# Eight-core fused cross-attention: batch 0 projected before its keys are turned, and another order of products in the last batch

## The diff under test

In batch 0, VectorE sums m_v and writes the low half of the turned x before it takes the moments of the keys, and the low half of M_v comes after the copies of m. TensorE does both projections first, then turns the keys and folds half of M_1, then both scores, and the spread of the bias row follows them. ScalarE and VectorE follow in the same order. In the last batch the layer-1 projection of the batch before is taken out of the loop and cut into two parts, which stand on either side of the turn of o_hat, tile 0; the scores of that projection stand after the product of o, tile 0, with fc_W in place of before it. The product of c with Wvo takes attention "a" ahead of the wait for "v". Near the end the product of row tile 1 of the batch before is cut in high and low passes around the mix, and the two tiles of the last output are done one after the other in place of interleaved. The number of passes is unchanged.

```diff
@@ -382,10 +382,10 @@
                                        stop=c == chunks - 1 and (h, g) == last)
                 return mm
 
-            def project(bank, k, source, passes=PASSES, parts=range(NC)):
+            def project(bank, k, source, passes=PASSES, parts=range(NC), first=0):
 
                 for j in parts:
-                    at = (j - parts[0]) * L
+                    at = first + (j - parts[0]) * L
                     mm = product3(bank[:, at:at + L], lambda h, c: M[k][:, h, c, j * P:(j + 1) * P],
                                   lambda g, c: source[:, g, c, :], ND, passes)
                 return mm
@@ -422,9 +422,9 @@
             def turned_keys(tile):
                 return [tile[:, t, c * P:(c + 1) * P] for c in range(NC) for t in range(NK)]
 
-            def attention_out(bank, t):
-
-                for k in "av":
+            def attention_out(bank, t, attentions="av"):
+
+                for k in attentions:
                     for c in range(NC):
                         for h, g in ((HI, HI), (HI, LO), (LO, HI)):
                             mm = pe.matmul(bank[:, :], cT[k][:, h, c, t * P:(t + 1) * P], Wvo[k][:, g, c, :],
@@ -559,18 +559,18 @@
 
             project(F1, "a", xT).then_inc(s["q_a_done"], 1)
             pe.wait_ge(s["M_split"], 2 * ND)
-            turn_keys(0)
             pe.wait_ge(s["m_copied"], 2)
             project(F2, "v", xT).then_inc(s["q_v_done"], 1)
+            turn_keys(0)
+            fold_M_half(2, "1", 0)
             pe.wait_ge(s["q_a_split"], 1)
             pe.wait_ge(s["kT_a_split"], 1)
             scores(A2, "a", kT["a"]).then_inc(s["s_a_done"], 1)
-            fold_M_half(2, "1", 0)
-            pe.wait_ge(s["O_split"], 2)
-            fold_row("v", row_part)
             pe.wait_ge(s["q_v_split"], 1)
             pe.wait_ge(s["kT_v_split"], 1)
             scores(A0, "v", kT["v"]).then_inc(s["s_v_done"], 1)
+            pe.wait_ge(s["O_split"], 2)
+            fold_row("v", row_part)
             fold_M_half(2, "1", 1)
             pe.wait_ge(s["probs_a"], 1)
             turn(A1, turned_probs("a")).then_inc(s["pT_a_done"], 1)
@@ -665,12 +665,12 @@
                 pe.wait_ge(s["rows_v_split"], a + 1)
                 pe.wait_ge(s["pT_v_split"], a + 1)
                 mix(A1, "v", rows_split["v"]).then_inc(s["c_v_done"], 1)
+                if i == LAST:
+                    break
                 if "F" in stages:
                     pe.wait_ge(s["yT0_split"], f + 1)
                     pe.wait_ge(s["yT1_split"], f + 1)
                     project(F1, "1", yT).then_inc(s["q_1_done"], 1)
-                if i == LAST:
-                    break
                 pe.wait_ge(s["c_a_split"], a + 1)
                 pe.wait_ge(s["c_v_split"], a + 1)
                 attention_out(A2, 0).then_inc(s["attn0_done"], 1)
@@ -687,16 +687,18 @@
 
 
             g, z, f = LAST - 1, LAST - 1, LAST
+            keys, key_rows, mixed = layer_keys(f)
             pe.wait_ge(s["c_a_split"], f + 1)
+            attention_out(A2, 0, "a")
             pe.wait_ge(s["c_v_split"], f + 1)
-            attention_out(A2, 0).then_inc(s["attn0_done"], 1)
+            attention_out(A2, 0, "v").then_inc(s["attn0_done"], 1)
             attention_out(A1, 1).then_inc(s["attn1_done"], 1)
-            pe.wait_ge(s["q_1_split"], g + 1)
-            pe.wait_ge(s["kT_1_split"], g + 1)
-            scores(F2, "1", kT["1"], [0])
+            pe.wait_ge(s["yT0_split"], g + 1)
+            pe.wait_ge(s["yT1_split"], g + 1)
+            project(F1, "1", yT, PASSES, [0])
             pe.wait_ge(s["o_hat_ready"], NT * f + 1)
             turn(A0, turned_rows(o_hat, 0)).then_inc(s["oT0_done"], 1)
-            scores(F2, "1", kT["1"], [1], K).then_inc(s["s_1_done"], 1)
+            project(F1, "1", yT, PASSES, [1], L).then_inc(s["q_1_done"], 1)
             pe.wait_ge(s["oT0_high"], f + 1)
             pe.wait_ge(s["z0_ready"], z)
             product_rows(N0, oT, 0, Wfc, ND, HIGH_LEFT)
@@ -705,13 +707,16 @@
             turn(A2, turned_rows(o_hat, 1)).then_inc(s["oT1_done"], 1)
             pe.wait_ge(s["oT0_split"], f + 1)
             product_rows(N0, oT, 0, Wfc, ND, LOW_LEFT).then_inc(s["fc0_done"], 1)
+            pe.wait_ge(s["q_1_split"], g + 1)
+            pe.wait_ge(s["kT_1_split"], g + 1)
+            scores(F2, "1", kT["1"]).then_inc(s["s_1_done"], 1)
             pe.wait_ge(s["oT1_high"], f + 1)
             pe.wait_ge(s["z1_ready"], z)
             product_rows(N1, oT, 1, Wfc, ND, HIGH_LEFT)
+            pe.wait_ge(s["y0_ready"], f + 1)
+            turn(A0, turned_rows(layer_rows(f), 0)).then_inc(s["yT0_done"], 1)
             pe.wait_ge(s["oT1_split"], f + 1)
             product_rows(N1, oT, 1, Wfc, ND, LOW_LEFT).then_inc(s["fc1_done"], 1)
-            pe.wait_ge(s["y0_ready"], f + 1)
-            turn(A0, turned_rows(layer_rows(f), 0)).then_inc(s["yT0_done"], 1)
             pe.wait_ge(s["exp_1"], g + 1)
             turn(F0, turned_probs("1")).then_inc(s["pT_1_done"], 1)
             pe.wait_ge(s["o1_ready"], f + 1)
@@ -730,7 +735,6 @@
             pe.wait_ge(s["pT_1_split"], g + 1)
             mix(F2, "1", rows_split["1"], LOW_RIGHT, [0])
             mix(F2, "1", rows_split["1"], PASSES, [1], L).then_inc(s["c_1_done"], 1)
-            keys, key_rows, mixed = layer_keys(f)
             pe.wait_ge(s["q_1_high"], f + NC)
             pe.wait_ge(s["kT_1_split"], f + 1)
             scores(F1, "1", keys, [0], passes=HIGH_LEFT)
@@ -739,11 +743,13 @@
             scores(N0, "1", keys, [1]).then_inc(s["s_1_done"], 1)
             pe.wait_ge(s["c_1_high"], z + 1)
             product_rows(A0, cT["1"], 0, Wvo["1"], NC, HIGH_LEFT)
-            for t, bank in ((0, F0), (1, N1)):
-                pe.wait_ge(s["exp_1"], f + 1 + t)
-                turn(bank, turned_probs("1", [t])).then_inc(s["pT_1_done"], 1)
+            pe.wait_ge(s["exp_1"], f + 1)
+            turn(F0, turned_probs("1", [0])).then_inc(s["pT_1_done"], 1)
             pe.wait_ge(s["c_1_split"], z + 1)
             product_rows(A0, cT["1"], 0, Wvo["1"], NC, LOW_LEFT).then_inc(s["z0_done"], 1)
+            pe.wait_ge(s["exp_1"], f + 2)
+            turn(N1, turned_probs("1", [1])).then_inc(s["pT_1_done"], 1)
+            product_rows(A1, cT["1"], 1, Wvo["1"], NC, HIGH_LEFT)
             c_banks = (F2, A2)
             pe.wait_ge(s["rows_1_split"], f + 1)
             pe.wait_ge(s["pT_1_high"], f + NT)
@@ -752,13 +758,12 @@
             pe.wait_ge(s["pT_1_split"], f + NT)
             for j, bank in enumerate(c_banks):
                 mix(bank, "1", key_rows, LOW_RIGHT, [j]).then_inc(s["c_1_done"], 1)
-            product_rows(A1, cT["1"], 1, Wvo["1"], NC).then_inc(s["z1_done"], 1)
+            product_rows(A1, cT["1"], 1, Wvo["1"], NC, LOW_LEFT).then_inc(s["z1_done"], 1)
             pe.wait_ge(s["c_1_high"], f + NC)
-            for t, bank in ((0, F1), (1, N0)):
-                product_rows(bank, mixed, t, Wvo["1"], NC, HIGH_LEFT)
+            product_rows(F1, mixed, 0, Wvo["1"], NC, HIGH_LEFT)
             pe.wait_ge(s["c_1_split"], f + NC)
-            for t, bank in ((0, F1), (1, N0)):
-                product_rows(bank, mixed, t, Wvo["1"], NC, LOW_LEFT).then_inc(s[f"z{t}_done"], 1)
+            product_rows(F1, mixed, 0, Wvo["1"], NC, LOW_LEFT).then_inc(s["z0_done"], 1)
+            product_rows(N0, mixed, 1, Wvo["1"], NC).then_inc(s["z1_done"], 1)
 
         @block.scalar
         def _(act):
@@ -902,15 +907,15 @@
 
             fold_v_was_read(act)
             high_q("a", F1, 1)
+            high_q("v", F2, 1)
             high_keys(0)
             high_rows("a", a_hat, 1)
             high_rows("v", v_hat, 1)
-            high_q("v", F2, 1)
             scale_fc_rows()
             exponentials("a", A2, 1)
             weigh("a", 1)
+            copy_M(0)
             copy_row(bias_attn, row_bank["v"], 1)
-            copy_M(0)
             exponentials("v", A0, 1)
             weigh("v", 1)
             high(flat(pT["a"], HI), A1[:, :], "pT_a", 1)
@@ -982,7 +987,6 @@
 
             g, z, f = LAST - 1, LAST - 1, LAST
             keys, key_rows, mixed = layer_keys(f)
-            high_q("1", F1, g + 1)
             act.wait_ge(s["ctx1_loaded"], 16 * (f + 1))
             act.wait_ge(s["c_a_done"], f + 1)
             act.copy(flat(key_rows, HI), rows_of(ctx1_in)).then_inc(s["rows_1_high"], 1)
@@ -992,8 +996,9 @@
             normalise_o(f, 0)
             high(in_tile(oT, HI, row_tile(0)), in_bank(A0, row_tile(0), ND), "oT0", f + 1)
             normalise_o(f, 1)
+            high_q("1", F1, g + 1)
+            high(in_tile(oT, HI, row_tile(1)), in_bank(A2, row_tile(1), ND), "oT1", f + 1)
             exponentials("1", F2, g + 1)
-            high(in_tile(oT, HI, row_tile(1)), in_bank(A2, row_tile(1), ND), "oT1", f + 1)
             high(in_tile(yT, HI, row_tile(0)), in_bank(A0, row_tile(0), ND), "yT0", f + 1)
             high(flat(pT["1"], HI), F0[:, :], "pT_1", g + 1)
```

(29 more changed lines are left out.)

## The computation

```python
# x: (32,256,512), ctx_512: (32,256,256), fside: (32,256,256), all f32
def cma(x1, x2, ...):                      # layer 0, once with ctx ("a"), once with fside ("v")
    q = ln(x1) @ Wq + bq
    k = ln(x2) @ Wk + bk
    v = ln(x2) @ Wv + bv
    attn = softmax(q @ k.T * 512 ** -0.5)
    return (attn @ v) @ Wo + bo
o = cma(x, ctx_512) + cma(x, fside) + x
y = ln(o) @ fc_W + fc_b + o
# layer 1 ("1"), keys and values from ctx_512 without a layer norm
Q, K, V = y @ Wq + bq, ctx_512 @ Wk + bk, ctx_512 @ Wv + bv
out = y + (softmax(Q @ K.T * 512 ** -0.5) @ V) @ Wo + bo
```

## The kernel as it stood

| | before |
|---|---|
| time, median of 2 runs (lowest to highest) | 212.52 us (211.98 to 213.06) |
| time of the profiled execution | 212.17 us |
| its span, slowest core (core 2) | 209.9 us |
| spans of all eight cores | 207.7 to 209.9 us |
| busy share on core 2: TensorE matmul / VectorE / ScalarE / GpSimd | 96% / 68% / 48% / 52% |
| share of the chain that ended last: TensorE / VectorE | 83% / 11% |
| mean granted TensorE clock, cores 2, 3, 4 | 0.989, 0.992, 0.989 |
| the same, cores 0, 1, 5, 6, 7 | 1.000 each |

### Its profile

How to read it: one execution, slowest core, us unless ns; L and a number is a source line. 1 busy time by engine, 2 the same in 40 slices (tenths; PEclk the granted TensorE clock), 3 DMA queues, 4 the chain that set the end, 5 groups by cost and what they waited for, 6 DMA issues and landing times.

```text
span 209.9 us, 3717 instructions; the slowest of 8 cores (207.7 to 209.9 us)
## 1 busy us (share of the span) xinstructions
PE 202.4 (96%) x1348; PEld 179.7 (86%) x1348; DVE 143.0 (68%) x358; ACT 100.2 (48%) x216; POOL 109.2 (52%) x124
## 2 busy tenths in 40 slices
PE   8999999899999999999999999999999999979993
PEld 8774899899999789889989998998999898758881
DVE  0259779763737997698579688757838576757662
ACT  2037924957587424836405744621573353433520
POOL 4022075999590999689244398704639204480400
PEclk9999999979999999999999999999999999999998
DMA  6999999700030042301500302210001400000013
GB/s 128 326 271 362 305 321 331 257 13 2 5 100 3 0 100 86 118 0 47 153 3 0 99 8 96 58 46 2 0 0 53 125 25 3 0 0 0 0 53 150
DMA packets 9819, 19.15 MB, mean 91 GB/s; under 512 B 837, under 2 KB 4933, under 8 KB 9802
## 3 DMA queue, kind: packets, MB, share of 16 engines
q1 hardware_dynamic: 9802, 18.92, 28.8%
HBM read 16.82 MB, written 2.10 MB: 90 GB/s over the span
## 4 chain that ended last, share of the span: by engine, by line
PE 83%; DVE 11%; issue 2%; ACT 2%; DVEq 1%; POOL 0%; POOLq 0%
PE bank L381 46%; PE bank L461 17%; PE bank L402 9%; PE bank L430 7%; PE bank L542 2%; DVE t_Wfc L1215 1%; DVE t_m_raw L1159 1%; PE bank L509 1%; DVE t_m_part_v L1191 1%; DVE bank L1180 1%; PE bank L536 1%; ACT t_probs L800 1%; DVE t_exp_bias L1055 1%; DVE t_top L1044 1%; DVE t_o_stats L1115 1%
## 5 line engine op out<-in xcount | busy, mean ns | idle before, releaser
L381 PE MATMUL bank<-t_Wfc,t_oT 128*128 128x512 f32 x96 | 23.7, 399 | 1.1 <-ACT t_oT L768 1.1
L461 PE MATMUL bank<-t_raw_qk 128*128 128x128 f32 (+2 forms) x160 | 23.2, 304 | 0.0
L461 PEld LDWEIGHTS bank<-t_raw_qk 128*128 128x128 f32 x160 | 21.4, 197 | 1.9 <-issue 0.8
L381 PEld LDWEIGHTS bank<-t_Wfc,t_oT 128*128 128x128 f32 x96 | 17.6, 188 | 5.6 <-ACT t_oT L768 1.8
L461 PE MATMUL bank<-t_raw_vo 128*128 128x128 f32 (+1 forms) x144 | 22.2, 311 | 0.0
L461 PEld LDWEIGHTS bank<-t_raw_vo 128*128 128x128 f32 x144 | 17.7, 192 | 3.7 <-issue 3.7
L1417 POOL TENSOR_TENSOR t_rstd<-t_var,t_power 128x6 f32<-128x6 f32 (+2 forms) x5 | 5.9, 1183 | 19.6 <-DVE t_var L1105 19.6
L1499 POOL TENSOR_TENSOR t_row_part<-t_row_part,t_row_slots 128x512 f32<-128x512 f32 x8 | 10.2, 1277 | 10.3 <-ACT t_row_slots L813 9.8
L1479 POOL TENSOR_TENSOR t_y<-t_y,t_bias 128x512 f32<-128x512 f32 x6 | 7.6, 1286 | 14.5 <-DVE t_shift L1074 14.5
L381 PE MATMUL bank<-t_xT,t_M_a 128*128 128x256 f32 x96 | 13.2, 299 | 0.0
L430 PE MATMUL bank<-t_Wvo_a,t_cT_a 128*128 128x512 f32 x48 | 13.0, 405 | 0.0
(11 more groups left out here) (223 smaller groups left out, 494.5 us busy)
## 6 DMA issues: line engine op xcount, KB each, us to landing
t_x_in<-x SPq DMA_DIRECT2D x4, 512.0 KB, 4.2
t_ctx_in<-ctx SPq DMA_DIRECT2D x8, 256.0 KB, 3.1
t_raw_qk<-qk_a SPq DMA_DIRECT2D x4, 384.0 KB, 5.8
t_raw_vo<-vo_a SPq DMA_DIRECT2D x2, 768.0 KB, 9.9
t_raw_qk<-qk_v SPq DMA_DIRECT2D x2, 768.0 KB, 13.0
t_raw_vo<-vo_v SPq DMA_DIRECT2D x2, 768.0 KB, 18.2
t_raw_qk<-qk SPq DMA_DIRECT2D x2, 768.0 KB, 18.7
t_raw_vo<-vo SPq DMA_DIRECT2D x2, 768.0 KB, 17.2
```

Source lines behind the costliest of these rows:

```text
L381: mm = pe.matmul(out, left(h, c), right(g, c), start=c == 0 and (h, g) == (HI, HI), stop=c == chunks - 1 and (h, g) == last)
L461: mm = pe.matmul(out[:, at:end], left(e), right(e)[:, at:end], start=e == 0, stop=e == NE - 1)
```

## Expected

TensorE, busy 96% of the span, was taken as the bound. Last batch -1.95 us plus batch 0 +1.0 us net gave about -1.0 us; with a chance of -4, the forecast was 211.0 us, range 208.6 to 212.8.

## Measured

Slower: a run takes 0.96% more time than it did.

The changed kernel is slower. Its median is 214.22 us (11 runs, 213.63 to 214.62 us but for one of 236.22) against 211.98 us for the kernel before (10 runs of the same comparison, 211.74 to 213.06), a ratio of 1.0096 with a 95% interval of 1.0079 to 1.0113: about 2.0 us, or 2.2 us between the medians.

What follows compares the result with a forecast made beforehand.

Steps and rivals of the forecast that it cites:

- The idle of 0.76 us before the small products of m goes: Batch 0, before the projections: TensorE's 0.76 us wait for the low half of turned x goes, with the keys' moments later.
- The fallen clock after it may go (1.36 us): Batch 0, right after that idle: TensorE's granted clock of 0.66 over 4 us, costing 1.36 us, may go too.
- Batch 0 loses 1.0 us net: Batch 0: later scores "a" delay the softmaxes and the VectorE chain to the low half of xT; 1.0 us lost net.
- The 2.8 us itself: Batch 0 on TensorE: scores "a", behind both projections and a fold, come some 2.8 us later.
- The last batch brings 1.95 us: Last batch: filled waits and an earlier output tile bring 2.35 us, less 0.4 us of new waits.
- The filled wait for oT: Last batch: pieces of the projection and the scores fill TensorE's 1.15 us wait for oT.
- the earlier of the last two additions: Very end: one of two output tiles, both added after TensorE stopped (1.41 us), is done earlier, gaining 0.7 us.
- the 0.4 us allowed for them: Last batch: some new waits, put at 0.4 us and taken off the 2.35 us gain.
- The strongest other way: VectorE chain slips 2.8 us, TensorE's clock falls again (1.4 us), last batch brings 1.95: 214.8 us; no separate chance given.

## Review

### Why the prediction was wrong

The prediction was 211.0 us, with a small gain as the likeliest case and 212.8 us as the upper bound; the kernel took 214.22 us. The main cause of the loss is the place of the keys' moments on VectorE. Moved behind the sum of m_v (2.04 us and 0.2 us for its last step) and the low half of turned x (1.28 us), they end 3.7 us later (38.3 against 34.7 us, mean of eight cores), and GpSimd, which normalises the keys with them and only then goes on with the sums of the bias rows, ends those sums that much later. ScalarE scales the rows of fc behind those sums and ahead of the softmax of "a", and TensorE spreads the bias row behind them too. Added to the changed last batch, with the old order of TensorE and ScalarE in batch 0, the late moments cost 3.9 us of the mean span of a core (over the cores with a mean granted clock above 0.97; the low half of M_v was late too, but TensorE did not wait for it); with these two consumers of the sums moved behind the softmax of "a" and the scores of "v", they cost 0.8 us. Both figures include falls of TensorE's clock, which came on every core with the two waits and on almost none without. Among cores with a full clock (mean 0.995 or more) the late moments still cost about 1.7 us without the two waits, so the waits are the larger part and not the whole. In the whole change, moving ScalarE's scaled rows alone behind the softmax of "a" gave only 0.2 us: the exponentials of "a" started 0.96 us earlier, but VectorE's sums for u, which follow them, then took 5.5 us beside GpSimd's adds in place of 4.7 us. With the moments put back and the rest of the whole change kept, the mean span fell by 1.6 us.

Step by step:

- **The idle of 0.76 us before the small products of m goes.** Right: TensorE went on from the fold to these products without a wait.
- **The fallen clock after it may go (1.36 us).** Right for that place: the granted clock was 1.00 from 36 to 48 us on all eight cores. But three cores of eight had fallen there before, and five fell after, at 80 to 84 us, when TensorE had waited 1.5 us for the low half of xT. On the cores that fell, the 24 matmuls of the projection of "a" for batch 1 took 3.87 to 4.60 us; on those that did not, 2.98 us. The Trainium skill, TensorE: Matmul & The Clock Gate, Part 1 on the clock gate, says that a throttled clock is the default and activity releases it; the rows agree, as the clock came back under the dense projections (2.89 to 2.99 us for the next 24).
- **Batch 0 loses 1.0 us net, because the scores of "a" come 2.8 us later on TensorE and the softmaxes about 2 us later.** This is the step that failed, in its size and in its cause. Batch 0 alone cost 3.44 us of the mean span. The 2.8 us itself was right: on core 0 the exponent bias of "a" was ready at 51.79 us in place of 48.96. But the exponentials started 4.2 us later (53.26 against 49.09 us), since in the changed kernel they wait for the row sums. With the moments back in their place and everything else of batch 0 changed, the cost was 1.9 us, part of it clock falls. The prediction followed VectorE from the scores to xT, rightly, and never asked who else reads what the moved moments feed. The rows were there; this is core 0 of the kernel before, which kept a full clock:

```profile
40.81 5.39 POOL L1499 TENSOR_TENSOR t_row_part<-t_row_part,t_row_slots 128x512 f32<-128x512 f32 x4
...
46.64 2.55 ACT L829 ACTIVATE t_row_slots<-t_raw_fc,t_cols 128x512 f32<-128x512 f32 x4
...
48.29 0.67 DVE L1048 TENSOR_SCALAR t_exp_bias_a<-t_top_a 128x2 f32<-128x2 f32 x1
...
49.09 0.46 ACT L800 ACTIVATE t_probs_a<-bank,t_exp_bias_a 128x256 f32<-128x256 f32 x1
```

  GpSimd's sums ended at 46.20 us, ScalarE scaled the rows of fc from 46.64 to 49.19 us, and the exponentials of "a" started at 49.09, back to back, with the exponent bias ready at 48.96. The wait for the sums had no slack before the change on such a core.
- **The last batch brings 1.95 us.** Right in sign, mechanism and nearly in size: alone it brought 1.53 us. The filled wait for oT and the earlier of the last two additions came as forecast, while new waits of TensorE of 0.32, 0.24 and 0.29 us, before the turn of y, its projection and a late part of the product with Wvo, together took more than the 0.4 us allowed for them.
- **The strongest other way (TensorE's order makes the VectorE chain slip 2.8 us and the clock falls once more, 214.8 us).** Its time is 0.6 us from the measured one, and the fall of the clock came on five cores. The turn of the keys of batch 1 slipped 2.2 us between the slowest cores, and from 76.6 to 77.3 us before to 80.3 to 80.8 us after between cores that had a full clock all the way. The nearness of the sum is in part luck: what set the slip was the wait for the row sums, which this way does not have, and the last batch brought less than it took. The stated range left this way out.

### What to carry to other kernels

Before a piece of work is moved later on one engine, follow its result through every engine that reads it, up to the first reader with no slack; here the reader that mattered was two engines away and belonged to another computation. When two changes both delay the same start, undo each alone: the costs (3.9 and 1.9 us) did not add, and putting back only the smaller one, TensorE's order, gave nothing. A change with a winning and a losing part should be measured in parts: the last-batch part alone was 1.5 us faster than the kernel before. And when mean spans are compared, count the cores whose clock fell in each kernel: a difference between them can be the clock and not the work.

### What the runs showed of the hardware

VectorE's sums for u, which read two tensors in SBUF each, slow down beside GpSimd's adds. The three of them took 2.33 us when GpSimd was idle, 3.22 us when its adds ran beside part of them, and 5.01 us when they ran beside all. The first step, with one tensor, took 1.47 us where it began 0.08 us after a GpSimd add of 1.27 us had begun (53.86 and 53.78 us, the changed kernel, core 5), and 0.49 us where the add beside it was nearly over (50.06 us, the add ended at 50.21 us, in the kernel whose softmaxes don't wait for the row sums, core 0). The Trainium skill, GPSIMD Engine Reference, 1. Specifications, says that GpSimd's SBUF interfaces are shared with VectorE and contend with instructions in a 2-port mode or with two SBUF inputs; the rows of the three sums agree. A side effect is seen in the kernel before on cores 3 and 0, whose GpSimd began to work on the keys within 0.03 us of each other. On core 3, whose clock fell, one projection took 4.49 us in place of 2.98 and ScalarE started the scaled rows of fc 1.6 us later (48.21 against 46.64 us), but the core escaped this contention (0.49 + 2.33 us in place of 1.46 + 3.22 us), and its turn of the keys came 1.2 us later.

TensorE's clock fell on some cores and not on others after the same wait. After the change all eight cores waited 1.53 to 1.55 us at 80 to 81 us, with the granted clock from 80 to 84 us at 0.57 to 0.78 on five cores and 1.00 on three. In the kernel whose softmaxes don't wait for the row sums, the wait at the same place was 1.01 to 1.04 us on all eight cores, and none fell. So the wait opens the risk, and which core pays for it differs from core to core; since the slowest core sets the time, such a risk nearly always costs: in each of the eleven executions of the changed kernel without slow cores, the longest span was that of a core whose clock had fallen (mean 0.982 to 0.991).
